# A global maximum spread by TensorE instead of GpSimd, and two more clip rows on ScalarE

## The chip, the core and the metric

The kernel runs on one core of a Trainium2 chip. The core has TensorE (PE, matrix products), VectorE (DVE), ScalarE (ACT), GpSimd (POOL) and SyncE (SP, which here only issues DMA transfers). The metric is the device time of one execution in microseconds (us), lower is better. Timestamps below count from the start of the profiled span.

## The reference

One block of a network: gated cross-attention (16 heads, 2048 queries, 1601 keys), then a gated FFN whose weights and activations are rounded to 8-bit integers. The change lies in the last step, between the FFN's hidden activation and its down projection:

```python
def _act_fake_quant(x, clip_factor):
    scale = jax.nn.sigmoid(clip_factor) * jnp.max(jnp.abs(x)) / QMAX      # one scale for the whole tensor
    return jnp.clip(_ste_round(x / scale), -QMAX - 1.0, QMAX) * scale

gate = jnp.einsum('bsh,ih->bsi', xq, _weight_fake_quant(w_gate))          # 2048 x 704
up = jnp.einsum('bsh,ih->bsi', xq, _weight_fake_quant(w_up))
h = _act_fake_quant(jax.nn.silu(gate) * up, clip_down[0])
return jnp.einsum('bsi,hi->bsh', h, _weight_fake_quant(w_down))           # 2048 x 256
```

The scale needs the largest magnitude of the whole 2048 x 704 tensor before a single element can be rounded. That makes a barrier: nothing of the down projection can start before it.

## The kernel before

The kernel is written by hand, engine by engine: each engine has its own stream of instructions in program order, and semaphores join the streams. Nothing reorders them. It has three parts: preparation, attention (16 group steps, most of the time) and the FFN at the end. The change touches the FFN only.

The hidden activation `hid` lies transposed: partitions are channels, in six row tiles of 128 (`IT` = 6, the last has 64), and the free axis is the 2048 tokens, in four blocks of 512 (`NB` = 4). The stages around the change are:

1. For each of 24 tiles TensorE makes gate and up (L897). ScalarE applies silu (L654) and copies up (L656) for 15 of the tiles, whose product GpSimd forms (L532); VectorE forms the other nine (L1205) and takes the largest magnitude of each tile per partition (L1212).
2. L1214 reduces these 24 columns to one number per partition, `HMAX`, and raises `hmax_ready`. GpSimd's `partition_all_reduce` (L536) makes the maximum over the partitions, `HALL`, on all of them. VectorE turns it into the scale and its inverse (L1216, L1217) and raises `sch_ready` (L1218).
3. Rounding adds and later takes off a large constant, `MAGIC`. Of each block ScalarE rounds rows 0 to 2 and row 5 (L660), and GpSimd rounds rows 3 and 4 (`LENT` = 3, L541, three instructions for blocks 1 to 3, each raising `hp_ready`). For block 0 VectorE rounds rows 0 and 1 (L1223) and ScalarE the rest.
4. Clipping writes bf16 integers to `hq`. For block 0 VectorE does both limits (L1231, L1232). For the other blocks ScalarE does the lower limit of rows 0 and 1 (`LOWERED` = 2) and of row 5 with a Relu (L664), VectorE the upper limit of those (L1245) and both limits of rows 2 to 4. Each piece raises `hq_ready`.
5. TensorE makes y for the four token tiles of a block (L908: 24 products of 128x256, six for each token tile) as soon as `hq_ready` says that the block is whole. VectorE scales y out of PSUM (L1251), GpSimd adds the residual for blocks 0 to 2 (L544), VectorE for block 3 (L1254), SyncE stores (L432).

VectorE's order is clip 0, clip 1, scale 0, clip 2, scale 1, clip 3, scale 2, scale 3. Between stage 2 and stage 5 TensorE runs 48 products of the identity with itself that nobody reads (`WARM_H`, L717); each is two instructions in the trace.

Of the kernel before, what the change touches and what calls it, by code (L numbers as in the profile page):

```python
# [53 lines left out]
ROOT_GUESS = 1597463007.0  # L54


WARM, WARM_LOAD, WARM_X, WARM_H = 14, 54, 44, 48
LAG = 2
PRING = 4
HALVES = D // P  # L60
# [61 lines left out]
def build(nc, x, ctxT, WqT, WkT, WvT, WoP, bq, bk, bv, bo, wg, wu, wd, g_x, g_f, clip_x, clip_d, out):  # L122
    with ExitStack() as ctx:
# [127 lines left out]
        gu_mm, silu_ready, up_ready, h_pool, h_ready = (sem("gu_mm"), sem("silu_ready"), sem("up_ready"), sem("h_pool"), sem("h_ready"))  # L251
        table_in = sem("table_in")

        hmax_ready, hmax_all, sch_ready, hu_ready, hp_ready = (sem("hmax_ready"), sem("hmax_all"), sem("sch_ready"), sem("hu_ready"), sem("hp_ready"))
        hl_ready, hq_ready = (sem("hl_ready"), sem("hq_ready"))

        d_mm, y_tmp, y_ready, y_last, stored = (sem("d_mm"), sem("y_tmp"), sem("y_ready"), sem("y_last"), sem("stored"))
# [16 lines left out]
        stored_by = lambda r, n: sum(16 if PARTED[i][0] == "k" else 32 for i in range(r, n, PSLOTS))  # L274
        width = lambda e: KCH[e[2]][1] if e[0] == "k" else QB

        LENT, LOWERED = 3, 2
        OWN = 2

        POOLED = [k for k in range(NB * IT - 2) if k % 3 != 2]  # L280
# [156 lines left out]
        def _(pool):  # L437
# [90 lines left out]
            for k in POOLED:  # L528
# [3 lines left out]
                pool.tensor_tensor(hid[0:r, i, QB * n:QB * n + QB], silu[0:r, k % 4, :], upb[0:r, k % 4, :], ALU.mult).then_inc(h_pool, 1)  # L532
                if r < P:
                    pool.wait_ge(h_pool, pooled(k))
            pool.wait_ge(hmax_ready, 1)
            pool.partition_all_reduce(col(HALL), col(HMAX), P, RMAX).then_inc(hmax_all, 1)  # L536

            pool.wait_ge(sch_ready, 1)
            for n in range(1, NB):
                h = hid[:, LENT:IT - 1, QB * n:QB * n + QB]  # L540
# [7 lines left out]
        def _(act):  # L548
# [118 lines left out]
            for n in range(NB):  # L667

                i0, i1 = (OWN, IT - 1) if n == 0 else (0, LENT)
                round_h(n, P, i0, i1)  # L670
                round_h(n, ILAST, IT - 1, IT)
                if n:
                    act.wait_ge(hu_ready, 2 * n + 2)
                    lower_clip_h(n, P, 0, LOWERED)
                    lower_clip_h(n, ILAST, IT - 1, IT)


# [1 line left out]
        def _(pe):  # L679
# [218 lines left out]
                mm.then_inc(gu_mm, 1)  # L898
            tile_read(pe, NB * IT - 4)
            keep_warm(WARM_H, 0)  # L900

            for t in range(TOK):
                pe.wait_ge(hq_ready, 3 * (t // 4) + 2)
                if t >= 6:
                    pe.wait_ge(y_tmp, t - 5)
                for i in range(IT):
                    r = irows(i)
                    mm = pe.matmul(PS[:, t % 6, 0:D], hq[0:r, i, P * t:P * t + P], wdT[0:r, i, :], start=(i == 0), stop=(i == IT - 1))  # L908
                mm.then_inc(d_mm, 1)
# [3 lines left out]
        def _(dve):  # L913
            chained = [0]

            def link(ins):

                chained[0] += 1
                ins.then_inc(stat_ch, 1)
                dve.wait_ge(stat_ch, chained[0])  # L920
# [291 lines left out]
                    last = dve.tensor_reduce(hm[0:r, q:q + 1], hid[0:r, i, QB * n:QB * n + QB], AX.X, ALU.max, apply_absolute_value=True)  # L1212
            link(last)
            dve.tensor_reduce(col(HMAX), hm[:, 0:NB * IT], AX.X, ALU.max).then_inc(hmax_ready, 1)  # L1214
            dve.wait_ge(hmax_all, 1)
            link(dve.tensor_scalar(col(SH), col(HALL), col(SIGD), 1.0 / QMAX, ALU.mult, ALU.mult))  # L1216
            link(dve.reciprocal(col(INVH), col(SH)))  # L1217
            dve.sem_inc(sch_ready, 1)  # L1218
# [7 lines left out]
            def clip_h(n):  # L1226

                q = lambda r, i0, i1: hq[0:r, i0:i1, QB * n:QB * n + QB]

                def both(r, i0, i1):  # L1230
                    link(dve.tensor_scalar(q(r, i0, i1), hid[0:r, i0:i1, QB * n:QB * n + QB], -MAGIC, QMAX, ALU.add, ALU.min))  # L1231
                    dve.tensor_scalar(q(r, i0, i1), q(r, i0, i1), -QMAX - 1, None, ALU.max).then_inc(hq_ready, 1)  # L1232

                if n == 0:
                    dve.wait_ge(hu_ready, 1)
                    both(P, 0, IT - 1)
                    dve.wait_ge(hu_ready, 2)
                    both(ILAST, IT - 1, IT)
                else:
                    dve.wait_ge(hu_ready, 2 * n + 1)  # L1240
                    dve.wait_ge(hp_ready, n)
                    both(P, LOWERED, IT - 1)
                    for k, (r, i0, i1) in enumerate(((P, 0, LOWERED), (ILAST, IT - 1, IT))):
                        dve.wait_ge(hl_ready, 2 * n - 1 + k)
                        dve.tensor_scalar(q(r, i0, i1), q(r, i0, i1), 2 * QMAX + 1, -QMAX - 1, ALU.min, ALU.add).then_inc(hq_ready, 1)  # L1245

            def scaled(n):
# [55 lines left out]
```

## Time and profile before

| | us |
|---|---|
| median of three runs | 731.51 (729.9 to 732.38) |
| the profiled execution | 726.04 |
| its span | 724.2 |
| TensorE busy in the span | 686.3 (95%) |
| VectorE busy | 615.3 (85%) |
| ScalarE busy | 532.8 (74%) |
| GpSimd busy | 132.9 (18%) |
| last gate/up product to the end of the span | 36.6 |

The profiled execution took 726.04 us, 1.84 us more than its span. Reading: "busy" is the time in which an engine executes, "idle before, <-X" says what ended a wait, and the chain is followed back from the last instruction. POOLq, SPq and DVEq are the engines' instruction queues. A single-precision product is two matrix instructions and two weight loads in the trace. MODIFY_POOL_CONFIG is an instruction of GpSimd that the program's text doesn't show; the builder puts it around `partition_all_reduce`.

### The profile page before, as it was taken

To read this page: it belongs to the slowest core of one execution; us is meant where nothing else is said; L and a number is where in the kernel's file an instruction comes from. 1 tells how busy PE (TensorE), PEld (TensorE's weight loads), DVE (VectorE), ACT (ScalarE), POOL (GpSimd) and SP (SyncE) were. 2 spreads that over 40 slices of the span, in tenths; PEclk is the share of its full clock that TensorE was granted. 3 is DMA by queue.
4 is the path that set the end of the run, shared out by engine and by line. 5 is a ranking of instruction groups with operands and counts; after the bars stand their busy time and mean duration, and the time that the engine had idled before them with its cause. 6 is when DMAs were issued, how large, how long until landed. Compare 5 with 4: busy or idle time off the path is not lost.

```text
span 724.2 us, 14754 instructions
## 1 busy us (share of the span) xinstructions
PE 686.3 (95%) x5988; PEld 313.1 (43%) x5988; DVE 615.3 (85%) x784; ACT 532.8 (74%) x971; POOL 132.9 (18%) x121
## 2 busy tenths in 40 slices
PE   5958999999999999999999999999999999998985
PEld 4824453443434343443434343434434344557473
DVE  5658677899999999999999999998999985668868
ACT  1414337888888888888888888888888876655962
POOL 9913373000000000000000000000000031301825
PEclk7979998999999999999999999999999999999999
DMA  9694359101010101101010101011000001000003
GB/s 257 165 139 153 108 130 148 40 11 25 10 33 10 25 12 31 32 8 32 13 26 9 32 11 24 18 25 32 10 11 10 4 10 49 9 2 1 0 2 117
DMA packets 27262, 32.33 MB, mean 45 GB/s; under 512 B 11997, under 2 KB 18910, under 8 KB 27194
## 3 DMA queue, kind: packets, MB, share of 16 engines
q1 hardware_dynamic: 26122, 29.02, 17.6%
q0 software_dynamic: 560, 2.16, 1.2%
q8 instruction: 47, 0.77, 0.5%
q10 hardware_dynamic: 512, 0.20, 0.2%
q14 instruction: 21, 0.17, 0.1%
HBM read 20.37 MB, written 10.08 MB: 42 GB/s over the span
## 4 chain that ended last, share of the span: by engine, by line
PE 83%; DVE 6%; ACT 5%; DMA 3%; issue 2%; SPq 0%; POOL 0%; DVEq 0%; ACTq 0%
PE PS L764 33%; PE PS L752 25%; PE PS L738 14%; PE PS L704 3%; PE PS L822 2%; DVE mx L982 1%; DMA KS<-k_scr 1%; PE PS L717 1%; ACT U L595 1%; ACT probs L606 1%; PE PS L710 1%; ACT V L654 1%; DVE xn L939 1%; PE PS L690 1%; PE PS L711 1%
## 5 line engine op out<-in xcount | busy, mean ns | idle before, releaser
L606 ACT ACTIVATE probs<-PS 128x512 f32<-128x512 f32 (+1 forms) x832 | 447.6, 596 | 79.1 <-PE PS L752 66.3
L982 DVE TENSOR_REDUCE mx<-PS 128x2 f32<-128x1024 f32 x384 | 460.7, 1220 | 40.6 <-PE PS L738 37.2
L764 PE MATMUL PS<-probs,V 128*32 128x256 f32 (+1 forms) x3328 | 263.6, 392 | 0.0
L752 PE MATMUL PS<-QS,KS 64*128 64x512 f32 (+1 forms) x832 | 219.9, 493 | 6.7 <-ACT probs L606 6.2
L738 PE MATMUL PS<-KS,QS 62*128 62x512 f32 (+1 forms) x1024 | 180.0, 368 | 11.0 <-DMA KS<-k_scr 7.5
L752 PEld LDWEIGHTS PS<-QS,KS 64*128 64x128 f32 (+1 forms) x832 | 83.8, 179 | 181.8 <-ACT probs L606 160.9
L764 PEld LDWEIGHTS PS<-probs,V 128*32 128x32 f32 (+1 forms) x3328 | 67.3, 108 | 134.9 <-ACT probs L606 113.1
L738 PEld LDWEIGHTS PS<-KS,QS 62*128 62x128 f32 x1024 | 96.0, 189 | 26.9 <-DVE mx L982 10.5
L516 POOL TENSOR_TENSOR big<-U,R 128x512 f32<-128x512 f32 x15 | 19.2, 1280 | 468.0 <-DMA R<-r_scr 468.0
L717 PE MATMUL PS<-ident 128*128 128x128 f32 x320 | 38.7, 285 | 1.8 <-POOL ident L444 1.8
L717 PEld LDWEIGHTS PS<-ident 128*128 128x128 f32 x320 | 38.4, 201 | 2.6 <-POOL ident L444 1.8
L985 DVE TENSOR_REDUCE mx<-PS 128x8 f32<-128x528 f32 x32 | 22.7, 709 | 13.6 <-PE PS L738 11.4
L587 ACT ACTIVATE probs<-PS,bq_sb 128x512 fp32r<-128x512 f32 x8 | 5.5, 687 | 30.3 <-PE PS L704 30.3
L897 PE MATMUL PS<-probs,QSf 128*128 128x512 bf16 (+1 forms) x96 | 22.1, 380 | 2.0 <-ACT probs L637 1.1
L1049 DVE SCALAR_TENSOR_TENSOR x_sb<-PS,scal,x_sb 128x256 f32<-128x256 f32 x16 | 7.6, 480 | 17.5 <-PE PS L822 16.7
L908 PE MATMUL PS<-QSf,big 128*128 128x256 bf16 x96 | 15.5, 294 | 6.0 <-DVE big L1245 3.3
L532 POOL TENSOR_TENSOR KSf<-V 128x512 f32<-128x512 f32 x15 | 18.8, 1271 | 12.1 <-ACT V L656 12.1
L464 POOL TENSOR_TENSOR probs<-probs 128x512 f32<-128x512 f32 (+2 forms) x11 | 13.0, 1180 | 39.5 <-ACT probs L588 39.5
L704 PE MATMUL PS<-big,probs 128*128 128x512 f32 x32 | 18.9, 719 | 0.0
L654 ACT ACTIVATE V<-PS,winv 128x512 f32<-128x512 f32 (+1 forms) x24 | 16.2, 720 | 0.5 <-PE PS L897 0.5
L939 DVE TENSOR_SCALAR xn<-x_sb,mv,rstd 128x256 f32<-128x256 f32 x16 | 15.2, 1008 | 0.1
L1212 DVE TENSOR_REDUCE hmx<-KSf 128x1 f32<-128x512 f32 (+1 forms) x24 | 14.9, 672 | 0.0
(148 smaller groups left out, 388.3 us busy)
## 6 DMA issues: line engine op xcount, KB each, us to landing
KS<-k_scr SPq DMA_DIRECT2D x24, 200.1 KB, 10.9
q_scr<-probs SPq DMA_DIRECT2D x16, 256.0 KB
QS<-q_scr SPq DMA_DIRECT2D x32, 128.0 KB, 3.0
k_scr<-probs SPq DMA_DIRECT2D x6, 400.0 KB
x_sb<-in_x SPq DMA_DIRECT2D x4, 512.0 KB, 10.6
QS<-q_scr SPq DMA_DIRECT2D x32, 64.0 KB, 2.3
out<-xn SPq DMA_DIRECT2D x16, 128.0 KB, 1.8
R<-r_scr SPq DMA_DIRECT2D x60, 32.0 KB, 1.8
```

The costliest lines, as they stand in the source:

```text
L516: pool.tensor_tensor(dst, U[:, n % 2, :], R[:, :], ALU.mult).then_inc(u_free, 1)
L606: act.activation(probs[0:r, (KT * g + kt) % PRING, j, :], PS[0:r, (GH * q + j) % SCR, :], ACT.Exp, scale=SCALE).then_inc(exp_done, 1)
L654: act.activation(silu[0:r, k % 4, :], PS[0:r, 2 * (k % 4), :], ACT.Silu, scale=winv[0:r, 0, i:i + 1]).then_inc(silu_ready, 1)
L704: mm = pe.matmul(dst[:, :], wq_sb[:, a, P * m:P * m + P], xnT[:, a, QB * c:QB * c + QB], start=(a == 0), stop=(a == 1))
L717: pe.matmul(PS[:, bank, 0:P], ident[:, :], ident[:, :], start=True, stop=True)
L738: mm = pe.matmul(PS[:, bank + e, k * w:k * w + w], QR[r0:r0 + SHIFT, g, p, P * t:P * t + P], KR[r0:r0 + SHIFT, PAIRS * g + p, n0:n0 + w], ...
L752: pe.matmul(PS[0:r, i % SCR, :], KR[r0:r0 + HALF, PAIRS * g + p, P * kt:P * kt + r], QR[r0:r0 + HALF, g, p, :], start=True, stop=True).the ...
L764: mm = pe.matmul(PS[32 * j:32 * j + 32, SCR, c0:c0 + QB // 2], V[0:r, kt, GH * g + j, :], probs[0:r, (KT * g + kt) % PRING, j, c0:c0 + QB ...
L897: mm = pe.matmul(PS[0:r, 2 * (k % 4) + w, :], wT[:, w, a, P * i:P * i + r], xqT[:, a, QB * n:QB * n + QB], start=(a == 0), stop=(a == 1))
L939: dve.tensor_scalar(xn[:, t, :], x_sb[:, t, :], mv[:, t, 0:1], rstd[:, t:t + 1], ALU.subtract, ALU.mult).then_inc(xn_ready, 1)
L982: dve.tensor_reduce(top[:, p, :, t], PS[:, bank:bank + 2, :], AX.X, ALU.max).then_inc(mx_reduced, 1)
L985: dve.tensor_reduce(top[:, p, :, :], src, AX.X, ALU.max).then_inc(mx_reduced, 1)
```

## The change

Two edits. First, the maximum over partitions is made without GpSimd. VectorE multiplies the identity by `HMAX` (a diagonal matrix, L1219 of the new kernel), TensorE multiplies a matrix of ones by it, so each partition receives all 128 values in a row, and VectorE reduces that row from PSUM (L1221). The 48 filler products become 22 ahead of that product and 24 behind it. Second, ScalarE does the lower clip of rows 0 to 2 in one instruction, of row 3 in another one, which waits for GpSimd's rounding, and of row 5 (`LOWERED` = 4); VectorE keeps both limits of row 4 only and has three pieces of upper clip.

```diff
-WARM, WARM_LOAD, WARM_X, WARM_H = 14, 54, 44, 48
+WARM, WARM_LOAD, WARM_X, WARM_H, WARM_D = 14, 54, 44, 22, 24
...
-        LENT, LOWERED = 3, 2
+        LENT, LOWERED = 3, 4
...
-            pool.wait_ge(hmax_ready, 1)
-            pool.partition_all_reduce(col(HALL), col(HMAX), P, RMAX).then_inc(hmax_all, 1)
-
...
-                    lower_clip_h(n, P, 0, LOWERED)
+                    lower_clip_h(n, P, 0, LENT)
+                    act.wait_ge(hp_ready, n)
+                    lower_clip_h(n, P, LENT, LOWERED)
                     lower_clip_h(n, ILAST, IT - 1, IT)
...
             keep_warm(WARM_H, 0)
+            pe.wait_ge(spread_ready, 1)
+            pe.matmul(PS[:, 1, 0:P], ones, diag[:, 0, :], start=True, stop=True).then_inc(spread_mm, 1)
+            keep_warm(WARM_D, 0)
...
-                pe.wait_ge(hq_ready, 3 * (t // 4) + 2)
+                pe.wait_ge(hq_ready, 4 * (t // 4) + 2)
...
-            dve.wait_ge(hmax_all, 1)
+            dve.wait_ge(hmax_ready, 1)
+            dve.tensor_scalar(diag[:, 0, :], ident[:, :], col(HMAX), None, ALU.mult).then_inc(spread_ready, 1)
+            dve.wait_ge(spread_mm, 1)
+            link(dve.tensor_reduce(col(HALL), PS[:, 1, 0:P], AX.X, ALU.max))
...
-                    dve.wait_ge(hu_ready, 2 * n + 1)
                     dve.wait_ge(hp_ready, n)
                     both(P, LOWERED, IT - 1)
-                    for k, (r, i0, i1) in enumerate(((P, 0, LOWERED), (ILAST, IT - 1, IT))):
-                        dve.wait_ge(hl_ready, 2 * n - 1 + k)
+                    for k, (r, i0, i1) in enumerate(((P, 0, LENT), (P, LENT, LOWERED), (ILAST, IT - 1, IT))):
+                        dve.wait_ge(hl_ready, 3 * n - 2 + k)
```

On GpSimd, from the end of the first maximum to the end, "ISA" rows are instructions without a plain operation: the reduction over partitions (the one with an output) and the configuration ahead of it and behind it. Before:

```order
L527 ISA scal<-scal 128x1 [waits amax_ready]
L532 ISA
L532 TENSOR_TENSOR KSf<-V 128x512 [waits up_ready] x15
L536 ISA
L536 ISA scal<-scal 128x1 [waits hmax_ready]
L541 ISA
L541 TENSOR_SCALAR KSf<-KSf,scal 128x2x512 [waits sch_ready]
L541 TENSOR_SCALAR KSf<-KSf,scal 128x2x512 x2
L544 TENSOR_TENSOR xn<-xn,x_sb 128x256 [waits y_tmp] x12
```

And in the changed kernel (KSf holds `hid`, V holds silu and up):

```order
L528 ISA scal<-scal 128x1 [waits amax_ready]
L533 ISA
L533 TENSOR_TENSOR KSf<-V 128x512 [waits up_ready] x15
L539 TENSOR_SCALAR KSf<-KSf,scal 128x2x512 [waits sch_ready]
L539 TENSOR_SCALAR KSf<-KSf,scal 128x2x512 x2
L542 TENSOR_TENSOR xn<-xn,x_sb 128x256 [waits y_tmp] x12
```

The reduction and both configuration instructions around it are gone; the rounding stands right behind the products.

On VectorE, from the last reduction to the rounding of block 0, before:

```order
L1214 TENSOR_REDUCE scal<-hmx 128x1 [waits stat_ch]
L1216 TENSOR_SCALAR scal<-scal 128x1 [waits hmax_all]
L1217 RECIPROCAL scal<-scal 128x1 [waits stat_ch]
L1223 TENSOR_SCALAR KSf<-KSf,scal 128x2x512 [waits stat_ch]
L1231 TENSOR_SCALAR big<-KSf 128x5x512 [waits hu_ready,stat_ch]
```

And in the changed kernel (QSf holds the diagonal, PS is PSUM, big holds `hq`):

```order
L1217 TENSOR_REDUCE scal<-hmx 128x1 [waits stat_ch]
L1219 TENSOR_SCALAR QSf<-ident,scal 128x128 [waits hmax_ready]
L1221 TENSOR_REDUCE scal<-PS 128x1 [waits spread_mm]
L1222 TENSOR_SCALAR scal<-scal 128x1 [waits stat_ch]
L1223 RECIPROCAL scal<-scal 128x1 [waits stat_ch]
L1229 TENSOR_SCALAR KSf<-KSf,scal 128x2x512 [waits stat_ch]
L1237 TENSOR_SCALAR big<-KSf 128x5x512 [waits hu_ready,stat_ch]
```

VectorE waits for TensorE where it waited for GpSimd, with two more instructions of its own.

On ScalarE, the last two blocks' rounding and lower clips, before:

```order
L660 ACTIVATE KSf<-KSf,magic,scal 128x3x512
L660 ACTIVATE KSf<-KSf,magic,scal 64x512
L664 ACTIVATE big<-KSf,unmagic 128x2x512 [waits hu_ready]
L664 ACTIVATE big<-KSf,unmagic 64x512
L660 ACTIVATE KSf<-KSf,magic,scal 128x3x512
L660 ACTIVATE KSf<-KSf,magic,scal 64x512
L664 ACTIVATE big<-KSf,unmagic 128x2x512 [waits hu_ready]
L664 ACTIVATE big<-KSf,unmagic 64x512
```

And in the changed kernel:

```order
L658 ACTIVATE KSf<-KSf,magic,scal 128x3x512
L658 ACTIVATE KSf<-KSf,magic,scal 64x512
L662 ACTIVATE big<-KSf,unmagic 128x3x512 [waits hu_ready]
L662 ACTIVATE big<-KSf,unmagic 128x512 [waits hp_ready]
L662 ACTIVATE big<-KSf,unmagic 64x512
L658 ACTIVATE KSf<-KSf,magic,scal 128x3x512
L658 ACTIVATE KSf<-KSf,magic,scal 64x512
L662 ACTIVATE big<-KSf,unmagic 128x3x512 [waits hu_ready]
L662 ACTIVATE big<-KSf,unmagic 128x512 [waits hp_ready]
L662 ACTIVATE big<-KSf,unmagic 64x512
```

Of each block the first lower clip grows by a row, a second one joins it and waits for GpSimd, and the later blocks' rounding stands behind both.

## Rows read from the trace of the kernel before

**Rows 1.** The page: busy time, share of the span and instructions of each engine
```profile
PE 686.3 (95%) x5988; PEld 313.1 (43%) x5988; DVE 615.3 (85%) x784; ACT 532.8 (74%) x971; POOL 132.9 (18%) x121
```

**Rows 2.** The chain that ended last, 692 to the end: start us, us, what
```profile
692.65 2.50 issue
695.15 0.39 POOL scal L536
...
696.05 6.61 issue
702.66 1.11 POOL KSf L541
...
716.55 1.67 DVE xn L1251 x5
```

**Rows 3.** GpSimd's lines L536 and L541: count, duration in ns, first and last start
```profile
L536 POOLq MODIFY_POOL_CONFIG  x2: 11/11/11, 689.5 to 689.5; - x2
L536 POOL PARTITION_ALL_REDUCE scal<-scal x1: 378/378/378, 695.2 to 695.2; - x1
...
L541 POOL TENSOR_SCALAR KSf<-KSf,scal x3: 1105/1108/1544, 702.7 to 704.8; 128x1024 f32<-128x1024 f32 x3
L541 POOLq MODIFY_POOL_CONFIG  x2: 83/83/83, 695.5 to 695.5; - x2
```

**Rows 4.** Lines L1023 and L819, the same two operations for the output's scales
```profile
L1023 DVE TENSOR_SCALAR QSf<-ident,wsc x2: 279/284/288, 633.1 to 633.3; 128x128 f32<-128x128 f32 x2
...
L819 PE MATMUL PS<-QSf x4: 275/275/377, 645.0 to 645.4; 128*128 128x128 f32 x4
```

**Rows 5.** Groups by shape, VectorE, 690 to the end: count, busy us, mean ns, idle
```profile
L1212 DVE TENSOR_REDUCE hmx<-KSf 128x1 f32<-128x512 f32 x3 | 1.9, 670 | 0.0
...
L1245 DVE TENSOR_SCALAR big<-big 128x1024 bf16<-128x1024 bf16 x3 | 1.8, 585 | 0.0
...
L1214 DVE TENSOR_REDUCE scal<-hmx 128x1 f32<-128x24 f32 x1 | 0.2, 178 | 0.0
```

**Rows 6.** TensorE in order of time: start us, us, instruction, idle before
```profile
687.62 10.98 PE L717 MATMUL PS<-ident 128*128 128x128 f32 x96
701.29 4.96 PE L908 MATMUL PS<-QSf,big 128*128 128x256 bf16 x24 [2.69 <-DVE big L1232]
707.52 3.52 PE L908 MATMUL PS<-QSf,big 128*128 128x256 bf16 x24 [1.27 <-DVE big L1245]
...
716.61 3.52 PE L908 MATMUL PS<-QSf,big 128*128 128x256 bf16 x24 [1.01 <-DVE big L1245]
```

**Rows 7.** ScalarE in order of time, 696 to 711
```profile
696.07 4.64 ACT L660 ACTIVATE KSf<-KSf,magic,scal 128x1536 f32<-128x1536 f32 x4 [7.00 <-DVEq L1218]
700.74 1.76 ACT L664 ACTIVATE big<-KSf,unmagic 128x1024 bf16<-128x1024 f32 x2
...
708.85 1.76 ACT L664 ACTIVATE big<-KSf,unmagic 128x1024 bf16<-128x1024 f32 x2
```

**Rows 8.** Groups by shape, ScalarE, 690 to the end: count, busy us, mean ns
```profile
L664 ACT ACTIVATE big<-KSf,unmagic 128x1024 bf16<-128x1024 f32 x3 | 3.4, 1148 | 0.1
...
L664 ACT ACTIVATE big<-KSf,unmagic 64x512 bf16<-64x512 f32 x3 | 2.1, 705 | 0.0
```

**Rows 9.** VectorE in order of time, blocks 0 to 2
```profile
697.85 1.76 DVE L1231 TENSOR_SCALAR big<-KSf 128x2560 bf16<-128x2560 f32 x1 [0.96 <-ACT KSf L660]
...
700.52 0.40 DVE L1231 TENSOR_SCALAR big<-KSf 64x512 bf16<-64x512 f32 x1
...
703.90 2.05 DVE L1231 TENSOR_SCALAR big<-KSf 128x1536 bf16<-128x1536 f32 x1 [2.40 <-POOL KSf L541]
...
708.72 1.20 DVE L1231 TENSOR_SCALAR big<-KSf 128x1536 bf16<-128x1536 f32 x1
```

**Rows 10.** Stretches of 2 us: length, busy PE, PEld, DVE, ACT, POOL, granted clock, DMA
```profile
696.00:698.00 2.00, 2.00 (x21) 2.00 (x20) 0.91 (x2) 1.93 (x2) 0.00 (x0) 1.00 0.00 0
...
704.00:706.00 2.00, 2.00 (x10) 0.78 (x7) 1.97 (x2) 1.97 (x4) 2.00 (x2) 0.50 0.00 0
```

More of the change, by code:

```diff
@@ L252, in build @@
         table_in = sem("table_in")
-        hmax_ready, hmax_all, sch_ready, hu_ready, hp_ready = (sem("hmax_ready"), sem("hmax_all"), sem("sch_ready"), sem("hu_ready"), sem("hp_ready"))
+        spread_ready, spread_mm = (sem("spread_ready"), sem("spread_mm"))
+        hmax_ready, sch_ready, hu_ready, hp_ready = (sem("hmax_ready"), sem("sch_ready"), sem("hu_ready"), sem("hp_ready"))
         hl_ready, hq_ready = (sem("hl_ready"), sem("hq_ready"))
```

## The prediction

> **What bounds the kernel now.** I read the page first. TensorE is busy for 95% of the span [rows 1], but that is an average over attention, which the change leaves alone. So I went to the chain that ended last, from the final gate/up products on [rows 2]. The reader should see that TensorE isn't in it there. From 692.65, when the per-partition maximum is done, the chain has 2.50 us of nothing, GpSimd's 0.39 us reduction, then from 696.05 another 6.61 us of nothing until GpSimd's first rounding at 702.66. After that VectorE's clips and scalings carry the chain to the end. The last event that matters is the moment when block 3 of the clipped activation is whole: TensorE starts its last 24 products at 716.61 [rows 6]. What follows (four token tiles of products, scaling, residual, stores) isn't changed, and it takes 724.2 - 716.61 = 7.6 us. I therefore forecast the moment of block 3 and move the end with it.
>
> Next I asked GpSimd what those two silences are [rows 3]. A MODIFY_POOL_CONFIG stands at 689.5 and the reduction starts at 695.2, 5.7 us later, although its data were ready at 692.65. Another one stands at 695.5 and the first rounding starts at 702.66, 7.1 us later, although its scale was ready at 696.05. The two kinds of wait look alike, and neither has a releaser other than "issue". I take both as the loading of GpSimd's code for the operation that comes next.
>
> The Trainium skill, "GPSIMD Engine Reference", section "Instruction dispatch", says that the first call of a freshly loaded GpSimd kernel pays about 6 us, with nothing in the profile to show for it. The 5.7 us agrees; the 7.1 us is somewhat longer.
>
> **The change, part by part.** I count from S, the moment at which the scale is ready, 696.05 before.
>
> *The spread.* Removed: the wait from 692.65 to VectorE's next instruction, 2.50 + 0.39 + 0.03 = 2.92 us. Added, one behind the other: a diagonal of 128x128, 0.28 us [rows 4]; one single-precision product of 128x128, that is two passes. The filler products take 10.98 / 96 = 0.114 us from pass to pass [rows 6] and a pass lasts 0.275 us [rows 4], so two passes and the weights come to some 0.5 us; a reduction from PSUM of 128 elements, between 0.178 us for 24 and 0.67 us for 512 [rows 5], by the line through them 0.28; and four handovers of some 0.03 to 0.05 us. Sum 0.28 + 0.5 + 0.28 + 0.15 = 1.2 us. Gain 1.7 us, with 1.3 and 1.9 as bounds. The new S is 694.35.
>
> TensorE must be free for it. Its 22 fillers are 44 passes, 5.0 us from 687.62, and end at 692.65, just before the diagonal is ready at 692.96. The 24 fillers behind the product end near 693.5 + 5.5 = 699.0, ahead of the first block, so they hold nobody up.
>
> *GpSimd's rounding.* With both configurations gone around the second maximum, its three roundings start at S instead of S + 6.6 and end at about S + 3.5 to 3.8 (three of 1.1 to 1.5 us [rows 3]). The configuration behind the first maximum stays. VectorE's 2.40 us wait for GpSimd ahead of block 1 [rows 9] goes.
>
> But the roundings now lie beside VectorE's clip of block 0, which before ran alone from S + 1.8 for 1.76 us [rows 9]. A clip of 128x1536 took 2.05 us beside a rounding and 1.20 beside GpSimd's additions [rows 9], so such an overlap costs about 0.85 us. Block 0 was whole at 701.29, S + 5.24 [rows 6]. Bounds for the new moment are S + 5.24 (no contention) and S + 7.4 (VectorE held for two whole roundings, 2.2 us). I take one loss of some 1.0, S + 6.2, nearest to the row measured beside the same rounding.
>
> *The lower clips.* VectorE loses two rows of three in the two-sided clips (1.20 or 2.05 us for three [rows 9], 0.40 for a single row's width [rows 9]), and its upper clips grow from 0.585 for two rows [rows 5] by some 0.5. A block's work on VectorE falls by roughly 1 us. ScalarE pays. Its clip of 128x1024 takes 1.148 us and one of 512 elements 0.705 [rows 8], so each further 512 elements cost 0.44. The third row adds 0.44, and the fourth one, an instruction of its own, 0.705 less about 0.1 of overlap with its neighbour, as the pair of 1.148 and 0.705 takes 1.76 in all [rows 7]. That is 1.05 us a block.
>
> ScalarE starts at S and reaches its first lower clips at 700.74, S + 4.7. Block 3's lower clips started at 708.85, S + 12.8, two periods of 4.05 us later, and ended at S + 14.6 [rows 7]. Before, this had slack of 6 us. Now the start moves by 2 x 1.05 to S + 14.9, and the end to 14.9 + 1.76 + 1.05 = S + 17.7. VectorE's last upper clip behind it takes 0.3 to 0.4 us. Block 3 is whole at S + 18.1.
>
> *What is late next.* TensorE: from S + 6.2 three blocks of 3.52 us give S + 16.8. If the first block runs as before, 4.96 us [rows 6], it is S + 18.2. In that block the granted clock was 0.50, the 1.2 GHz level, between 704 and 706; it was 1.00 while the fillers ran [rows 10] and fell after an idle stretch of 2.69 us, while idle stretches of 1.27 and 1.01 us were followed by blocks of 3.52 us [rows 6]. The new idle stretch, 699.0 to 700.55, is 1.6 us, between those. VectorE: block 1's products end at S + 13.2 to 14.7, and scaling, one two-sided row and three upper clips need some 2.6 us more, S + 15.8 to 17.3. So ScalarE is the last by little, and TensorE nearly ties with it.
>
> **The sum.** Block 3 starts at 694.35 + 18.1 = 712.4 instead of 716.6. Gain 4.2 us. The profiled execution of 726.04 becomes 721.8. That execution is 5.5 us faster than the median of the runs shown; taken off the median of 731.51 the gain gives **727.3 us**.
>
> Of the 4.2 us, 1.7 come from the spread and 2.5 from GpSimd's early rounding. I expect close to nothing from the moved clips, because ScalarE becomes the pacer. With the old split VectorE would need per block one scaling and about 3.3 us of clips, and would come out near the same S + 18.
>
> **Rivals.**
>
> *Contention and clock.* VectorE is held for two whole roundings, S + 7.4, and the first block runs at 4.96 us: 7.4 + 4.96 + 7.04 = S + 19.4, gain 1.7 + (20.56 - 19.4) = 2.9, so 728.6. For it: the 2.05 us row [rows 9] and the 0.50 row [rows 10]. Against it: the clip of block 0 waits for ScalarE's rounding anyway, during which half of GpSimd's work gets done.
>
> The Trainium skill, "Advanced Engine Details and Errata", section "VectorE Performance Modes", says that GpSimd and VectorE's two-port instructions interfere or block each other, since they share a port. By that rule this rival is what happens. The 2.05 us beside 1.20 fits a partial block.
>
> *GpSimd's 6.6 us isn't code loading* but something that stays. Then block 1 is rounded at S + 7.7, and ScalarE, which reaches row 3 at S + 4.7 + 1.6 = 6.3, waits 1.4 us with the roundings of blocks 2 and 3 queued behind it: gain 4.2 - 1.4 = 2.8, 728.7. This is also the case that the change doesn't do what it says. Against it: both configuration instructions around the reduction vanish from GpSimd's stream.
>
> *The spread is no cheaper,* because handovers and the queue on TensorE eat it: up to 2.9 us for 1.2, gain 2.5, 729.0. Rows 4 and 6 speak against it.
>
> *Slower: TensorE loses its clock.* If TensorE is at 1.2 GHz when it comes to the 24 fillers, they take 11.0 us and end at 704.5, and four blocks of 4.96 us end at 724.3. Before, the last ended at 716.61 + 3.52 = 720.1. That is 4.2 us slower, 735.7. It needs the low level to last through the fillers and all four blocks; it decides for slower once the last products end after 722.3. Against it: the wait for the diagonal leaves TensorE idle for only about 0.3 us.
>
> **How the numbers follow.** Forecast 0.64, with a range of its own of 726.5 to 728.1; contention and clock 0.16; not code loading 0.06; spread no cheaper 0.05; lost clock 0.04; 0.05 for what I haven't seen, spread around no change. The range of 80% is 725.4 to 729.6: it takes in the first three rivals and, on both sides, the scatter of a median whose single runs span 2.5 us. A measurement of this kernel can tell about 0.3%, 2.2 us, from no change. The forecast lies above that by 2.0, the first three rivals by only 0.3 to 0.7, so a third of their weight falls to "same": faster 0.83, same 0.13, slower 0.04.
>
> **What would show it.** In the changed kernel's profile: 1.2 us from the last reduction to the scale's first step (right if 1.0 to 1.5); GpSimd's first rounding within 0.2 us of S; block 0 whole at S + 6.2; ScalarE without a gap from S to S + 17.7, its block period 5.1 us, and TensorE's last wait ended by an upper clip that waited for ScalarE. The prediction is wrong if GpSimd still sits idle for several us ahead of its roundings, if TensorE's last block follows its third without a wait, or if ScalarE waits for GpSimd.

## Result and profile after

| | before | changed |
|---|---|---|
| median of 22 runs, us | 727.77 | 724.89 |
| lowest and highest, us | 724.33, 732.38 | 720.6, 728.92 |
| profiled execution, us | 726.04 | 721.93 |
| its span, us | 724.2 | 720.1 |
| mean granted clock of the span | 0.976 | 0.976 |

The changed kernel takes 0.9947 of the time before, 95% interval 0.9924 to 0.9969: faster by 0.53%, which is 3.9 us of 727.77 with 2.3 to 5.5 as the interval. The two medians lie 2.9 us apart. The forecast in these terms was 727.3 / 731.51 = 0.9942. The first three rivals of the prediction, with gains of 2.9, 2.8 and 2.5 us, lie in that interval too, so the run times don't choose between them and the forecast; the profile has to. The forecast time itself, 727.3 with a range of 725.4 to 729.6, missed the measured 724.89. The kernel before has a median of 727.77 in 22 runs, 3.7 us below the median of three from which the time was taken.

The chain that ended last in the changed kernel, from the end of the tile maxima on (start us, us, what), answers to [rows 2]:

```profile
692.48 0.19 DVE scal L1217
...
692.69 0.30 DVE QSf L1219
...
693.03 0.50 PE PS L902 x2
...
693.56 0.30 DVE scal L1221
...
694.39 1.70 ACT KSf L658
...
696.19 2.67 DVE big L1237
...
700.81 8.47 PE PS L911 x48
...
709.30 0.42 DVE xn L1256
...
712.46 1.67 DVE xn L1256 x5
```

Both silences of 2.50 and 6.61 us are gone. TensorE, absent from this part of the chain before, now stands in it with two whole blocks. GpSimd and ScalarE in order of time (start us, us, instruction, idle before) answer to [rows 3] and [rows 7]:

```profile
694.46 4.83 POOL L539 TENSOR_SCALAR KSf<-KSf,scal 128x1024 f32<-128x1024 f32 x3 [5.17 <-DVEq L1224]
```

```profile
694.39 4.66 ACT L658 ACTIVATE KSf<-KSf,magic,scal 128x1536 f32<-128x1536 f32 x4 [5.30 <-DVEq L1224]
699.08 2.80 ACT L662 ACTIVATE big<-KSf,unmagic 128x1536 bf16<-128x1536 f32 x3
701.79 2.36 ACT L658 ACTIVATE KSf<-KSf,magic,scal 128x1536 f32<-128x1536 f32 x2
...
709.29 2.81 ACT L662 ACTIVATE big<-KSf,unmagic 128x1536 bf16<-128x1536 f32 x3
```

GpSimd rounds 0.1 us behind the scale, which is ready at S = 694.37, and not 6.6. ScalarE runs without a gap until 712.10 = S + 17.73, against S + 17.7 forecast. VectorE and TensorE in order of time answer to [rows 9] and [rows 6]:

```profile
696.19 2.66 DVE L1237 TENSOR_SCALAR big<-KSf 128x2560 bf16<-128x2560 f32 x1 [0.99 <-ACT KSf L658]
698.88 1.23 DVE L1238 TENSOR_SCALAR big<-big 128x2560 bf16<-128x2560 bf16 x1
```

```profile
687.63 5.18 PE L717 MATMUL PS<-ident 128*128 128x128 f32 x44
693.03 0.49 PE L902 MATMUL PS<-QSf 128*128 128x128 f32 x2 [0.22 <-DVE QSf L1219]
693.36 5.52 PE L717 MATMUL PS<-ident 128*128 128x128 f32 x48
700.81 15.38 PE L911 MATMUL PS<-QSf,big 128*128 128x256 bf16 x96 [1.93 <-DVE big L1238]
```

Block 0's first clip grew from 1.76 to 2.66 us beside GpSimd's roundings, and block 0 is whole at 700.81, S + 6.44. TensorE then runs all four blocks without a visible wait. The clock fell in the first of them, as before; stretches of 2 us (the figure behind the POOL column is the granted clock):

```profile
702.00:704.00 2.00, 2.00 (x12) 0.86 (x9) 1.45 (x5) 2.00 (x2) 0.79 (x2) 0.65 0.00 0
704.00:706.00 2.00, 2.00 (x10) 1.06 (x10) 0.82 (x3) 1.97 (x3) 1.33 (x2) 0.50 0.39 131
706.00:708.00 2.00, 2.00 (x16) 1.16 (x14) 1.97 (x6) 2.00 (x3) 0.84 (x1) 0.99 0.31 100
```

Up to the maxima the two profiled executions run alike: the last reduction of the 24 tile maxima ends at 692.65 before and 692.66 after. So I read what follows as one number, the **tail**, from that moment to the end of the span: 724.2 - 692.65 = 31.55 us before, 720.1 - 692.66 = 27.44 us after. The difference of 4.11 us is the change. Unlike the time of a whole run it doesn't hold the scatter of the stages ahead of it. Each tail is read from one profile.

### The profile page after: what moved, and what is told of

It is laid out like the page before. It is cut to its first block, busy times and chain, and to the rows that moved or that the text cites. A ratio compares the mean times of both kernels' runs of the same rounds, so it can differ in the third digit from the quotient of the medians.

```text
span 720.1 us, 14751 instructions
## 1 busy us (share of the span) xinstructions
PE 686.4 (95%) x5986; PEld 313.0 (43%) x5986; DVE 614.0 (85%) x789; ACT 536.7 (75%) x974; POOL 132.4 (18%) x120
## 3 DMA queue, kind: packets, MB, share of 16 engines
q1 hardware_dynamic: 26122, 29.02, 17.3%
## 4 chain that ended last, share of the span: by engine, by line
PE 85%; DVE 6%; ACT 5%; DMA 3%; issue 1%; SPq 0%; DVEq 0%; ACTq 0%
PE PS L764 33%; PE PS L752 25%; PE PS L738 14%; PE PS L704 3%; PE PS L822 2%; DVE mx L985 1%; DMA KS<-k_scr 1%; PE PS L717 1%; ACT U L593 1%; PE PS L911 1%; ACT probs L604 1%; PE PS L710 1%; ACT V L652 1%; DVE xn L942 1%; PE PS L690 1%
## 5 line engine op out<-in xcount | busy, mean ns | idle before, releaser
L1052 DVE SCALAR_TENSOR_TENSOR x_sb<-PS,scal,x_sb 128x256 f32<-128x256 f32 x16 | 7.6, 480 | 17.5 <-PE PS L822 16.8
L897 PEld LDWEIGHTS PS<-probs,QSf 128*128 128x128 bf16 (+1 forms) x96 | 8.7, 99 | 14.4 <-issue 3.1
```

The costliest lines, as they stand in the source:

```text
L897: mm = pe.matmul(PS[0:r, 2 * (k % 4) + w, :], wT[:, w, a, P * i:P * i + r], xqT[:, a, QB * n:QB * n + QB], start=(a == 0), stop=(a == 1))
```

## Experiments

The tails, in one table. Each is the span less the end of the last reduction over the tile maxima in the same profile.

| kernel | tail, us |
|---|---|
| before | 31.55 |
| new clips alone | 30.95 |
| both edits, GpSimd's reduction kept beside them | 31.06 |
| spread alone | 28.26 |
| changed | 27.44 |
| changed, fillers until block 0 | 27.44 |
| changed, GpSimd held | 27.42 |
| the same, one clip less on ScalarE | 27.54 |
| the same, and fillers until block 0 | 27.28 |
| changed, all fillers ahead of the spread | 33.63 |

How well a tail repeats is seen in three more profiles, of kernels that are unchanged behind the maxima and have more fillers early in the span: 27.43 and 27.66 us for the changed kernel, 31.49 for the kernel before. A difference of 0.2 us between two tails therefore says nothing.

**Spread alone.** The changed kernel with the old split of the clips.

```diff
-        LENT, LOWERED = 3, 4
+        LENT, LOWERED = 3, 2
...
-                    lower_clip_h(n, P, 0, LENT)
-                    act.wait_ge(hp_ready, n)
-                    lower_clip_h(n, P, LENT, LOWERED)
+                    lower_clip_h(n, P, 0, LOWERED)
```

> The changed kernel with the old split of the clips (ScalarE's lower clip on rows 0, 1 and 5 only). I read the tail, the time from the end of the last reduction over the 24 tile maxima to the end of the span: 31.5 us in the kernel before, 27.4 us in the changed one. Theory on record (the moved clips bring close to nothing): the tail stays within 0.5 us of 27.4, and block 3 starts within 0.5 us of the changed kernel's 712.7. Rival (VectorE becomes the pacer, since its clips of three rows cost about 3.3 us a block beside GpSimd's additions and TensorE's first block is slow): block 3 waits for VectorE until about 714.0, tail 28.8. Both expect the scale 1.7 us earlier than before and GpSimd's roundings right behind it.

Measured: 724.83 us against 726.34 before, ratio 0.9967 (0.9929 to 1.0005), which alone settles nothing. The tail is 28.26. Block 3 starts 20.6 us behind the maxima (718.44 - 697.84), 20.0 in the changed kernel (its last 3.52 us of products end at 716.19). TensorE in order of time:

```profile
706.00 11.92 PE L909 MATMUL PS<-QSf,big 128*128 128x256 bf16 x72 [1.93 <-DVE big L1236]
718.44 3.52 PE L909 MATMUL PS<-QSf,big 128*128 128x256 bf16 x24 [0.53 <-DVE big L1249]
```

A wait for VectorE is back ahead of block 3. The moved clips bring 0.8 us on top of the spread. In size that lies between the two expectations; in kind it is the rival, since block 3 waits for VectorE. Close to nothing was too low.

**New clips alone.** The kernel before with the second edit.

> The kernel before with the new split of the clips alone; GpSimd still makes the maximum. Theory (GpSimd's roundings come 6.6 us after the scale because of code loading, and ScalarE now stands behind the first of them): ScalarE waits about 1.4 us ahead of its clip of row 3 of block 1, block 3 is whole near 715.7 instead of 716.6, tail 30.6 us against 31.5. Rival (VectorE's work was the only limit of the old tail, ScalarE's wait is covered): block 3 at 714.2 and tail about 29. Slower than before if ScalarE's wait pushes block 3 beyond 716.6.

Measured: 726.4 against 726.34, ratio 1.0002 (0.9971 to 1.0033), tail 30.95, 0.6 us less than before. ScalarE in order of time:

```profile
704.14 1.58 ACT L664 ACTIVATE big<-KSf,unmagic 128x1536 bf16<-128x1536 f32 x1
707.54 1.33 ACT L664 ACTIVATE big<-KSf,unmagic 128x512 bf16<-128x512 f32 x2 [1.82 <-POOL KSf L541]
708.78 2.36 ACT L660 ACTIVATE KSf<-KSf,magic,scal 128x1536 f32<-128x1536 f32 x2
```

ScalarE waits 1.82 us for GpSimd's late rounding, with the next block's rounding queued behind. The first theory holds; the wait was 0.4 us longer than expected, and the tail 0.35 us.

**GpSimd's reduction kept, its result unused.** The changed kernel with one operation more on GpSimd.

```diff
+            pool.wait_ge(hmax_ready, 1)
+            pool.partition_all_reduce(scal[:, 20:21], col(HMAX), P, RMAX).then_inc(hmax_all, 1)
             pool.wait_ge(sch_ready, 1)
```

> The changed kernel, but GpSimd also does the old reduction over partitions, into a column that nobody reads. Theory (code loading around that operation): the reduction starts 5.7 us behind the last product, near 695.2, and the first rounding 7.1 us behind the reduction's configuration, near 702.7, although the scale is ready at 694.4; ScalarE waits for it, block 0 is whole 1.2 us sooner than in the changed kernel as no rounding lies beside its clip, block 3 is whole near 715.7, tail 30.6. So of the gain of 4.1 us only about 1 is left. Rival (the wait hangs on the scale or on VectorE's instructions, not on the reduction's code): first rounding within 1 us of the scale, tail 27.4 to 28.

Measured: one run of 730.17 us, tail 31.06. GpSimd in order of time, and the configuration ahead of the rounding:

```profile
699.80 0.38 POOL L537 PARTITION_ALL_REDUCE scal<-scal  x1 [5.84 <-issue]
707.36 3.47 POOL L542 TENSOR_SCALAR KSf<-KSf,scal 128x1024 f32<-128x1024 f32 x3 [7.18 <-issue]
```

```profile
L542 POOLq MODIFY_POOL_CONFIG  x2: 82/82/83, 700.1 to 700.2; - x2
```

The scale was ready at 699.05 in this run, 8.3 us ahead of the first rounding. So the wait follows the reduction and its configuration, not the scale or VectorE's instructions: 7.1 us from the configuration to the rounding, as in the kernel before. With that wait back, the changed kernel keeps 0.5 us of its 4.1. TensorE, finished with block 0 at 707.8, stood idle for 4.19 us, and the clock fell in that idle time, ahead of block 1. The instructions, then the stretch of 2 us ahead of block 1:

```profile
704.30 3.52 PE L914 MATMUL PS<-QSf,big 128*128 128x256 bf16 x24 [0.73 <-DVE big L1241]
712.01 12.48 PE L914 MATMUL PS<-QSf,big 128*128 128x256 bf16 x72 [4.19 <-DVE big L1253]
```

```profile
710.00:712.00 2.00, 0.00 (x0) 0.00 (x0) 2.00 (x5) 2.00 (x2) 0.82 (x1) 0.50 0.00 0
```

**Fillers until block 0.** `WARM_D` 32 instead of 24.

> The changed kernel with 32 filler products behind the spread instead of 24, so that they end near 700.7, where block 0 is whole at 700.8. Theory (the granted clock falls because TensorE stood idle for 1.9 us): the clock stays at 1.00, the first block takes 3.5 us instead of 4.9, a wait of about 1.1 us reappears ahead of block 3, which is whole at 712.4, and the tail is 27.2: the 1.4 us gained by TensorE are hardly worth 0.2, since ScalarE and VectorE come next. Rival (the clock falls for another reason, such as the kind of products): 0.50 again near 704, tail 27.4.

Measured: one run of 723.07 us, tail 27.44. TensorE in order of time:

```profile
694.56 7.31 PE L717 MATMUL PS<-ident 128*128 128x128 f32 x64
702.03 10.44 PE L911 MATMUL PS<-QSf,big 128*128 128x256 bf16 x72 [0.16 <-DVE big L1238]
713.65 3.53 PE L911 MATMUL PS<-QSf,big 128*128 128x256 bf16 x24 [1.19 <-DVE big L1250]
```

The clock stayed at 1.00, three blocks took 10.44 us, and a wait of 1.19 us reappeared ahead of block 3. Its chain runs through ScalarE's clips from the scale to block 3's last clips, for which VectorE waits 1.16 and 0.32 us. The 1.4 us that TensorE gained brought nothing, since ScalarE comes next at the same moment.

**All fillers ahead of the spread.** `WARM_H, WARM_D` 46, 0 instead of 22, 24.

> The changed kernel with all 46 fillers ahead of the spread's product and none behind it. This prices TensorE's queue, the mechanism of the rival that ends slower. Theory: the product waits for 92 filler passes, 10.5 us from the last gate/up product instead of 5.2, so the scale comes 5.1 us later, and TensorE then idles for some 7 us, after which block 0 runs at the lower clock (5 us or more). Tail (from the end of the last reduction over the tile maxima to the end of the span) 32.5 to 33.2 us, against 31.5 before and 27.4 in the changed kernel: slower than before the change. Rival (the product overtakes or the queue costs little): below 31.

Measured: one run of 725.71 us, tail 33.63: 2.1 us longer than before the change, and 0.4 us over the upper end of the expectation. VectorE waited 5.46 us for the product, and TensorE then stood idle for 7.25 us:

```profile
696.04 0.29 DVE L1221 TENSOR_REDUCE scal<-PS 128x1 f32<-128x128 f32 x1 [5.46 <-PE PS L902]
```

```profile
703.26 16.73 PE L911 MATMUL PS<-QSf,big 128*128 128x256 bf16 x96 [7.25 <-DVE big L1238]
```

The clock fell in that idle time (0.50 from 700 to 702) and stayed low through block 0 and until about 709.9; stretches of 2 us:

```profile
706.00:708.00 2.00, 2.00 (x10) 0.90 (x10) 0.54 (x2) 1.97 (x2) 1.11 (x2) 0.50 0.19 66
708.00:710.00 2.00, 2.00 (x11) 1.06 (x9) 0.92 (x3) 2.00 (x4) 0.83 (x2) 0.53 0.20 69
```

The place of the fillers is worth 6.2 us, more than the change. Of these, 4.9 are the queue: the scale is ready 6.6 us behind the maxima instead of 1.7. The other 1.3 are the lower clock, 16.73 us for the four blocks instead of 15.38. So each half of the rival that ends slower has a real price; only its condition wasn't met.

**GpSimd held** until VectorE's first clip is done.

```diff
+                if n == 2:
+                    pool.wait_ge(hq_ready, 1)
                 pool.tensor_scalar(h, h, col(INVH), MAGIC, ALU.mult, ALU.add).then_inc(hp_ready, 1)
```

> The changed kernel; GpSimd waits ahead of its second rounding until VectorE's first clip of block 0 is done (it waits for the first count of hq_ready). Theory (VectorE lost 1.2 us in block 0's clips to GpSimd's second and third rounding): the clips take 1.76 and 0.96 us again instead of 2.66 and 1.23, block 0 is whole 5.2 us behind the scale instead of 6.4, TensorE idles for 0.7 us only and keeps its clock. The end hardly moves, since ScalarE's lower clips end at scale + 17.7 in any case: block 3 near 712.4 on the changed kernel's time axis, tail 27.2. Rival (TensorE's chain from block 0 sets the end in the changed kernel, as its three waitless blocks say): tail 25 to 26.

Measured: one run of 721.87 us, tail 27.42. VectorE in order of time:

```profile
696.19 1.76 DVE L1239 TENSOR_SCALAR big<-KSf 128x2560 bf16<-128x2560 f32 x1 [0.97 <-ACT KSf L660]
697.98 0.96 DVE L1240 TENSOR_SCALAR big<-big 128x2560 bf16<-128x2560 bf16 x1
698.86 0.40 DVE L1239 TENSOR_SCALAR big<-KSf 64x512 bf16<-64x512 f32 x1
699.29 1.09 DVE L1240 TENSOR_SCALAR big<-big 64x512 bf16<-64x512 bf16 x1
700.32 1.20 DVE L1266 TENSOR_SCALAR QSf<-QSf,scal 128x256 f32<-128x256 f32 x1
```

The large clips took 1.76 and 0.96 us again, so their 1.2 us was contention with GpSimd. But the collision moved to the two short instructions behind them, 1.09 instead of 0.28 and 1.20 instead of 0.34 us: block 0 was whole only 0.36 us sooner. In this run the clock stayed at 1.00 after 1.54 us of idle time. Block 3 started at 712.45, where the expectation had 712.4, and the tail didn't move: it is ScalarE's again.

**The same with one clip less on ScalarE** (`LOWERED` = 3, rows 0 to 2 in one instruction, no clip of row 3).

> As the run with GpSimd held, and ScalarE's lower clip covers rows 0 to 2 and 5 only, in two instructions as before the change, VectorE doing both limits of rows 3 and 4. It takes 0.6 us a block off ScalarE. Theory (ScalarE, VectorE and TensorE tie near scale + 18): ScalarE ends at scale + 15.9, block 3 is whole near scale + 16.2 to 16.5, tail 25.4 to 25.8, that is about 2 us below the changed kernel, 0.991 of the kernel before. Rival (VectorE paces, at 3.7 us or more a block beside GpSimd's additions): tail 26.5 to 27.

Measured: 722.24 against 727.18, ratio 0.9946 (0.9912 to 0.998), tail 27.54, not 25.4. In this profile the clock fell after the same 1.54 us of idle time, and the first block took 4.85 us. ScalarE was done at 709.54, but block 3 started at 711.94, behind VectorE:

```profile
711.94 3.52 PE L911 MATMUL PS<-QSf,big 128*128 128x256 bf16 x24 [0.31 <-DVE big L1251]
```

The pacer is the rival's, and the tail is 0.5 us over the rival's 26.5 to 27.

**The load stage's fillers.** `WARM_LOAD` 84 instead of 54 in the changed kernel.

> The changed kernel with 84 instead of 54 filler products while the first K tiles travel through DRAM, at 25 to 45 us of the span. It asks why single runs of one kernel lie 8 us apart. In the profiles so far the mean clock of the stretch 50 to 100 us was 0.96 in the two short runs (724.2 and 720.1) and 0.85 to 0.90 in the longer ones, by stretches at 0.50 after TensorE's idle time of 7 us before 44 us. Theory: with fillers until about 44.0 the clock is 1.00 from 45 us on, 2 to 3 us are saved there, and the median falls to about 722. If the later stretches at 0.50 (60 to 90 us) come from the same idle time, the scatter shrinks too; rival: they come from the load of that stage itself, and the runs still spread over 6 us or more.

Measured: 716.95 against 727.18, ratio 0.9855 (0.9811 to 0.9899), four runs between 716.1 and 718.32. TensorE's stretches in that stage, first of the kernel before, then of this one:

```profile
40.00:45.00 5.00, 0.31 (x2) 0.31 (x4) 0.07 (x1) 0.00 (x0) 0.00 (x0) 0.55 1.02 148
45.00:50.00 5.00, 5.00 (x10) 1.81 (x10) 2.36 (x2) 0.34 (x1) 0.00 (x0) 0.50 1.06 138
...
70.00:75.00 5.00, 4.32 (x9) 1.65 (x8) 3.43 (x4) 0.60 (x1) 0.00 (x0) 0.66 0.45 147
```

```profile
40.00:45.00 5.00, 5.00 (x48) 4.88 (x46) 0.36 (x2) 0.00 (x0) 0.00 (x0) 1.00 1.01 149
45.00:50.00 5.00, 5.00 (x19) 2.02 (x18) 4.25 (x4) 1.26 (x2) 0.91 (x1) 1.00 1.06 160
...
70.00:75.00 5.00, 5.00 (x18) 1.91 (x16) 3.21 (x4) 2.48 (x4) 1.27 (x1) 1.00 0.35 99
```

The clock is 1.00 from 40 to 90 us, the tail is unchanged at 27.43, and the median lies 5 us below the expected 722: the gain isn't confined to the first 5 us behind the wait. The four runs span 2.2 us, but two later groups of runs with the same fillers, shown below, span 7.5 and 8.9, so four runs don't show that the scatter is gone. The expectation's reading that only the longer runs had a low clock between 50 and 100 us doesn't hold either: the run of 723.07 us with fillers until block 0, shorter than the profiled one of the kernel before, had 0.90 there.

**The kernel before with the same 84 fillers**, to time the change with less scatter.

> The kernel before, with 84 instead of 54 filler products at 25 to 45 us. Together with the next run it times the change with the scatter of that stage taken away. Theory (the scatter comes from TensorE's clock between 45 and 90 us and has nothing to do with the change): single runs within 3 us, median near 721.0, tail 31.5 us. Rival (the longer fillers help only together with the change): scatter of 6 us or more as in the kernel before.

Measured: 723.93 against 727.5, ratio 0.9944 (0.9916 to 0.9972); twelve runs between 721.93 and 726.8; tail 31.49. The scatter is 4.9 us where the runs of the kernel before beside it span 10.2. That is between the 3 us of the one expectation and the 6 of the other. The median came down by 3.6 us and not to 721.0; in this profile the mean clock from 60 to 90 us was still 0.94.

**The changed kernel with 84 fillers, once more.**

> The changed kernel with the same 84 filler products, once more, beside the kernel before with them. Theory: median 4.1 us below that one, which is the difference of the tails in the two profiles (31.5 against 27.4). Rival (part of the 0.53% measured is chance, the interval of the first comparison being 0.31% to 0.76%): 2.3 to 3 us, or 5 and more.

Measured: 718.17 against 727.5, ratio 0.9886 (0.9834 to 0.9937), six runs from 716.09 to 723.61, tail 27.66. Against the kernel before with the same fillers the medians differ by 5.8 us, in the rival's range of 5 and more and not at the 4.1 of the theory, while the tails differ by 31.49 - 27.66 = 3.8. The rest isn't in the part that the change touches: the mean clock from 60 to 90 us was 0.94 in the other profile and 1.00 in this one. Whether chance alone makes that difference stays open with six runs. They span 7.5 us, so no lesser scatter of the changed kernel shows here.

**All together:** 84 fillers in the load stage, 31 behind the spread, GpSimd held, `LOWERED` = 3.

> The changed kernel with 84 filler products in the load stage, 31 behind the spread instead of 24, GpSimd's second rounding held until VectorE's first clip is done, and ScalarE's lower clip on rows 0 to 2 and 5 in two instructions. Theory (the tail of 27.5 us with these clips came from the clock, which fell after TensorE's 1.5 us of idle time and cost the first block 1.3 us): with fillers until block 0 the first block takes 3.5 us, block 3 starts 18.4 to 19.0 us behind the last reduction instead of 20.0, and the tail is 26.0 to 26.5, about 1 us below the changed kernel's. Rival (VectorE paces it): tail 27.4 again. Median about 1 us below the previous run's.

Measured: 720.57 against 727.5, ratio 0.9912 (0.9874 to 0.9949), twelve runs from 717.96 to 726.85, tail 27.28. TensorE in order of time:

```profile
696.99 6.98 PE L911 MATMUL PS<-QSf,big 128*128 128x256 bf16 x48
704.49 3.52 PE L911 MATMUL PS<-QSf,big 128*128 128x256 bf16 x24 [0.52 <-DVE big L1251]
708.88 3.53 PE L911 MATMUL PS<-QSf,big 128*128 128x256 bf16 x24 [0.87 <-DVE big L1251]
```

The clock held, yet block 3 started 19.65 us behind the maxima (708.88 - 689.23), not 18.4 to 19.0. Both waits are for VectorE, which takes 4.4 us a block here, so the rival was right. With ScalarE's clip moved back, VectorE paces at the place where ScalarE did. The median was expected about 1 us below the previous run's 718.17 and lay 2.4 us above it. So the three further edits bring nothing that can be seen. The version to keep is the changed kernel with 84 fillers in the load stage: it is faster than the kernel before, at 0.9855 and 0.9886 in its two comparisons. Against the changed kernel's own 0.9947 the first interval (0.9811 to 0.9899) lies clear and the second (0.9834 to 0.9937) just touches, and the two were never timed side by side.

## Why the prediction was right, and where it was wrong

**The step that failed** is "taken off the median of 731.51 the gain gives 727.3 us". The gain was right in the profile, 4.11 us for 4.2; its base was not: the median of three runs stood 3.7 us above that of 22. On the base of 22 runs the same gain gives 723.6, which is 1.3 us below the measured 724.89 and well inside the width that was allowed. The working itself had noted that the profiled execution was 5.5 us faster than this median, and then used the median. It also allowed for "the scatter of a median whose single runs span 2.5 us", which was far too narrow: single runs of one kernel span 8 us. The measured 724.89 lies between the profiled execution less the gain, 721.8, and the forecast. The scatter goes with TensorE's clock. Of the changed kernel's 22 runs, the twelve with a mean clock of 0.973 or more took 720.6 to 724.97 us, the ten at 0.972 or less 725.97 to 728.92. The profiles show where the clock differs: in all of them it is 1.00 from 120 to 660 us, and between 45 and 120 us, behind TensorE's wait for the first K tiles, it differs from run to run. What sets it there stays open. With longer fillers ahead of that stretch twelve runs of the kernel before spanned 4.9 us, but twelve of the kernel with all edits together, which has the same fillers, spanned 8.9.

**The other steps, with what they measured:**

| step | forecast | measured |
|---|---|---|
| last reduction to the scale's first step | 1.2 us | 1.22 |
| the scale S | 694.35 | 694.37 |
| GpSimd's first rounding behind S | at once | 0.09 us |
| GpSimd's three roundings end | S + 3.5 to 3.8 | S + 4.92 |
| block 0 whole | S + 6.2 | S + 6.44 |
| ScalarE's period and end | 5.1, S + 17.7 | 5.10, S + 17.73 |
| VectorE's last clip of block 3 | S + 15.8 to 17.3, or behind ScalarE at S + 18.1 | S + 18.1 |
| TensorE done with block 2 | S + 16.8, or S + 18.2 at the lower clock | S + 18.3 |
| block 3's products start | 712.4 | 712.7 |
| from there to the end of the span | 7.6 us | 7.4 |
| gain in the profiled execution | 4.2 us | 4.11 |

The rows of the same operations in another stage [rows 4] priced the spread to 0.02 us, and the two durations of rows 8 priced a clip instruction that the trace of before did not contain (S + 17.73).

**Contention** cost 1.2 us on VectorE in block 0's two large clips, against 1.0 assumed, and 1.5 us on GpSimd (4.83 for three of 1.11 undisturbed), which the sum had put at 0.5 at most. The held run shows that it is the overlap with GpSimd. The Trainium skill says that GpSimd's instructions and VectorE's two-port instructions interfere with or block each other, since they share a port ("Advanced Engine Details and Errata", "VectorE Performance Modes"). The trace agrees in that both engines' instructions grow, VectorE's from 1.76 to 2.66 us and GpSimd's from 1.11 us undisturbed to a mean of 1.6 (4.83 / 3). The rival that the prediction made of it, block 0 at S + 7.4, didn't come.

**The clock** fell in the first block, the half of the contention rival that did come. Forecast was that ScalarE would be the last by little and TensorE nearly tie. In the changed kernel TensorE is the last by 0.2 to 0.3 us: no wait stands ahead of block 3. The sign that I named for a wrong step, the last block following its third without a wait, did appear, so the pacer was wrong. VectorE ties as well, which the working had missed: from the last tile of block 1 (709.30) to its last upper clip (712.45) it works without a gap, 3.2 us where the working had 2.6. That the gain still came out is in part luck. The prediction's own sums for ScalarE (S + 18.1) and for TensorE at the lower clock (S + 18.2) were 0.1 us apart, so the number didn't depend on which of them was last, and block 3's start, 0.2 us late, was made up for by a last stretch 0.2 us shorter. In the run with fillers until block 0 TensorE isn't the last any more and ScalarE is, and the tail stayed at 27.44: the paths lie within the 0.2 us to which a tail repeats.

**The shares** were wrong. "1.7 come from the spread and 2.5 from GpSimd's early rounding" treats as a sum what is a chain. With the quicker path to the scale but GpSimd's reduction and its wait kept, only 0.5 us remains, no more than the new clips bring alone (0.6); so the quicker path by itself brings nothing while the rounding is late. The "close to nothing" expected from the moved clips was 0.8 us: with the old split VectorE is the last, and block 3 starts 0.6 us later.

**Code loading** held in this sense: the delay comes with the reduction and its configuration. The unused reduction brought the 7.1 us back, and the rival fell. What GpSimd does in that time no run shows. That the first call of a freshly loaded kernel pays about 6 us for loading its code is what the Trainium skill says ("GPSIMD Engine Reference", "Instruction dispatch"). The trace of before shows 5.7 us ahead of the reduction, near that figure, and 7.1 behind it, which is more (7.5 in the run with the new clips alone).

**Slower rival.** Its condition, TensorE at the lower clock when it reaches the fillers, was not met: 48 passes took 5.52 us, as at full clock. The queue on TensorE, its other half, was priced at 4.9 us by the run with all fillers ahead, with 1.3 more for the lower clock behind it.

## What to carry to other kernels

An operation of GpSimd that is bracketed by configuration instructions, as `partition_all_reduce` is here, can cost much more than its own row: look for the first plain operation behind it, and count its delay as part of the price, since here the two waits that came with it were worth 3.6 of the 4.1 us (27.44 against 31.06). Where several engines end within a few tenths of a us of each other, moving work between them brings nothing; the changed kernel and four variants of it lie within 0.3 us. And before a forecast is given in absolute time, compare the profiled execution with the runs: if they differ by more than the expected gain, the base is the largest unknown and belongs into the range.

## What the runs showed of the hardware that I had not expected

- The place of fillers counted more than the change: 24 products moved ahead of the one that is waited for made the tail 6.2 us longer, 4.9 by the queue and 1.3 by the clock.
- After a stretch without work the granted clock didn't always fall. At 1.54 us of idle time it stayed at 1.00 in one run and fell to 0.50 in another; at 1.9 us it fell in all four profiles that had it, at 0.73 us it stayed.
- A filler stretch of 30 products more, while TensorE waits for a transfer at 37 to 45 us of the span, took 0.56% off the kernel before (interval 0.28% to 0.84%); the changed kernel went from 0.9947 to 0.9855 and 0.9886 of the kernel before. The single runs didn't draw together reliably: 4.9 us wide in twelve runs of the kernel before with these fillers, 7.5 in six of the changed kernel, 8.9 in twelve with all edits. The mean clock from 60 to 90 us, well behind that wait, was 0.94 in the profiles of before and after and 1.00 in the two of the changed kernel with these fillers. It doesn't tell the time by itself: it was 0.81 in the run of 730.17 us, but 0.83 in those of 723.07 and 721.87.
- GpSimd's and VectorE's collisions move with the start of GpSimd's work: holding it back spared two long instructions and slowed two short ones by 1.7 us together.
